# Last block of a two-layer token model: order of its weight preparation, place of its constants' loads, and place of logits, top-two and placing in VectorE's step

### What does this kernel compute?

```python
xn = rms(hidden_states, g1)
q = (xn @ qgroup(w_q).T).reshape(B, S, H, HD).transpose(0, 2, 1, 3)     # 8 heads of 128
k = (xn @ qgroup(w_k).T).reshape(B, S, KVH, HD).transpose(0, 2, 1, 3)   # 2 heads
v = (xn @ qgroup(w_v).T).reshape(B, S, KVH, HD).transpose(0, 2, 1, 3)
k = qgroup(k)
q = q * cos + rot_half(q) * sin
k = k * cos + rot_half(k) * sin
v = qgroup(v)
attn = jax.nn.softmax(causal(q @ k.T / sqrt(HD)))
h = hidden_states + (attn @ v) @ qgroup(w_o).T
hn = rms(h, g2).reshape(T, D)
logits = hn @ w_gate.T
tv, ti = jax.lax.top_k(softmax(logits), 2)                              # two of eight experts
moe = ...                                                               # each token's rows through its two experts
```

### Which lines change?

In `block1_weights` the aggregates and powers are issued ahead of the weights' scales and digits, ScalarE makes the high parts of the first 24 groups before it scales the other 16, and the barrier at the end goes. The constants of the steps are loaded behind the weights. In the steps, VectorE takes the logits one step later (tile t-3) and between the sum of squares and the digits of the keys; pick and placing go with them; GpSimd scatters one step later. TensorE gets one more wait in every fourth step: the ranks of the chunk before must have been read before the logits' products are written beside them in the same bank.

```diff
@@ block1_weights
                 sp.dma_start(st[:, 24:40, :]...).then_inc(loaded, 16)
+                constants(sp)
             def _(dve):
                 for t in range(TILES):
                     v.bn_stats(stats[:, t, :], core.h[:, t, :]).then_inc(s_st, 1)
-                dve.wait_ge(loaded, 80)
-                v.tensor_scalar(g1[:, :], g1[:, :], WS, None, ALU.mult).then_inc(g1_done, 1)
-                qn.vector(dve, 0, st[:, :, :])
                 for t in range(TILES):
                     dve.wait_ge(s_st, t + 1)
                     v.bn_aggr(mv[:, t, :], stats[:, t, :]).then_inc(s_mv, 1)
                 dve.wait_ge(s_mv, TILES)
                 v.tensor_scalar(ve[:, :], mv[:, :, 1], EPS, None, ALU.add).then_inc(s_rms, 1)
+                dve.wait_ge(loaded, 80)
+                v.tensor_scalar(g1[:, :], g1[:, :], WS, None, ALU.mult).then_inc(g1_done, 1)
+                qn.extremes(dve, 0, st[:, :, :], 0)
+                qn.scales(dve, 0)
                 dve.wait_ge(s_pow, 1)
...
                 v.tensor_scalar(ms[:, :], ms[:, :], EPS, None, ALU.add).then_inc(s_rms, 1)
+                dve.wait_ge(qn.s_small.sem, qn.s_small.value(0, 8))
+                for i in range(5):
+                    qn.digits(dve, 0, st[:, :, :], i)
                 dve.wait_ge(s_pow, 2)
...
             def _(act):
-                for g in range(40):
-                    act.wait_ge(qn.s_w3.sem, qn.s_w3.value(0, g // 8))
-                    nc.scalar.activation(st[:, g, :], st[:, g, :], ACT.Copy, scale=qn.s[:, g:g + 1]).then_inc(scaled, 1)
                 act.wait_ge(g1_done, 1)
-                for i, (hi, lo, by, _) in enumerate(moves):
-                    act.wait_ge(bk.full(("m", i)), bk.n_full(0, ("m", i)))
-                    nc.scalar.activation(hi, bk.tile(("m", i))[:, :], ACT.Copy, scale=by).then_inc(s_hi.sem, 1)
+                for groups, parts in ((range(24), range(6)), (range(24, 40), range(6, len(moves)))):
+                    for g in groups:
+                        act.wait_ge(qn.s_w3.sem, qn.s_w3.value(0, g // 8))
+                        nc.scalar.activation(st[:, g, :], st[:, g, :], ACT.Copy, scale=qn.s[:, g:g + 1]).then_inc(scaled, 1)
+                    for i in parts:
+                        hi, by = moves[i][0], moves[i][2]
+                        act.wait_ge(bk.full(("m", i)), bk.n_full(0, ("m", i)))
+                        nc.scalar.activation(hi, bk.tile(("m", i))[:, :], ACT.Copy, scale=by).then_inc(s_hi.sem, 1)
...
-    core.end_phase()
@@ block1
+        def constants(sp):
+            sp.dma_start(stg[:, :, :], a["w_gate_t"].rearrange("(k p) e -> p k e", p=P)).then_inc(loaded, 16)
...
+            pl.load(sp, a)
+            sp.dma_start(dest[:, :], a["destinations"]).then_inc(named, 16)
+            sp.dma_start(zero[:, :], a["padding_rows"]).then_inc(named, 16)
+
+        block1_weights(core, a, wh, wl, woh, wol, mv, rs, rk, rq, constants)
@@ block1, GpSimd
-                    if 0 <= t.k - 8 < TILES:
-                        scatter(t.k - 8)
+                    if 0 <= t.k - 9 < TILES:
+                        scatter(t.k - 9)
@@ block1, VectorE's step
                         nc.vector.tensor_scalar(ms[:, k4], ssq[:, k4], 1 / D, EPS, ALU.mult, ALU.add).then_inc(d_ms.sem, 1)
+                    if d.real():
+                        after(dve, full["g"], d, None, core.vector_waits)
+                        nc.vector.tensor_scalar(top.lg[:, d.k % U, 0:8], bank("g")[:, 0:8], 1 / WS, None, ALU.mult)\
+                            .then_inc(drained["g"].sem, 1)
+                        if d.k % U == U - 1:
+                            after(dve, drained["g"], d)
+                            top.pick(dve, d.k // U)
+                            pl.counted(dve, d.k // U)
+                        if d.k >= U and d.k % U == 1:
+                            placed(d.k // U - 1)
                     if f.real():
                         digits(f)
...
                         minus_max(n, 1)
-                    if c.real():
-                        after(dve, full["g"], c, None, core.vector_waits)
...
-                            placed(c.k // U - 1)
@@ block1, TensorE's step
                         free("g", c)
+                        q = (c.k - 1) // U - 1
+                        if q >= 0 and (c.k - 1) % U == 1:
+                            pe.wait_ge(ranks.drained(q), ranks.n_out(0, q))
```

More of the change, by code:

```diff
@@ L2086, in ffn0_attn1, with block1_weights @@
     core.end_phase()
-def block1_weights(core, a, wh, wl, woh, wol, mv, rs, rk, rq):
+def block1_weights(core, a, wh, wl, woh, wol, mv, rs, rk, rq, constants):
     nc = core.nc
@@ L2250, in block1 @@
         rq = sb("b1_rms_for_queries", [P, TILES], F32)
-        block1_weights(core, a, wh, wl, woh, wol, mv, rs, rk, rq)
         stg = sb("b1_stage_gate", [P, KD, 8], F32)
@@ L2259, in block1 @@
         g2 = sb("b1_g2", [P, KD], F32)
+        dest = sb("b1_destinations", [P, TILES], F32)
+        zero = sb("b1_zero_rows", [P, 2 * RW], F32)
+        top = TopTwo(core, "b1", sb)
+        pl = Places(core, "b1", sb, top, True)
+        pl.tile_expert, pl.tile_at = tile_expert, tile_at
+        loaded = core.sem("b1_loaded")
+        named = core.sem("b1_destinations_loaded")
+        def constants(sp):
+            sp.dma_start(stg[:, :, :], a["w_gate_t"].rearrange("(k p) e -> p k e", p=P)).then_inc(loaded, 16)
+            sp.dma_start(rot[:, :, :], a["rot_b1"]).then_inc(loaded, 16)
+            sp.dma_start(mask[:, :, :], a["unseen"]).then_inc(loaded, 16)
+            sp.dma_start(big[:, :], a["unseen_factor"]).then_inc(loaded, 16)
+            sp.dma_start(g2[:, :], a["g2_columns"]).then_inc(loaded, 16)
+            pl.load(sp, a)
+            sp.dma_start(dest[:, :], a["destinations"]).then_inc(named, 16)
+            sp.dma_start(zero[:, :], a["padding_rows"]).then_inc(named, 16)
+        block1_weights(core, a, wh, wl, woh, wol, mv, rs, rk, rq, constants)
         xn = sb("b1_xn", [P, XN, D], F32)
@@ L2262, in block1 @@
         hr = sb("b1_hn_rows", [P, HR, RW], F32)
-        dest = sb("b1_destinations", [P, TILES], F32)
         xh = sb("b1_xh", [P, 2, KD, P], F16)
@@ L2289, in block1 @@
         r2 = sb("b1_rms2", [P, U], F32)
-        zero = sb("b1_zero_rows", [P, 2 * RW], F32)
         slots = sb("b1_slots", [P, TILES, 2], I32)
-        top = TopTwo(core, "b1", sb)
-        pl = Places(core, "b1", sb, top, True)
-        pl.tile_expert, pl.tile_at = tile_expert, tile_at
         ranks = OneBank(core, "b1_rank", core.psum[7][:, 256:512])
@@ L2303, in block1 @@
         drained = {n: Done(core, f"b1_{n}_drained") for n in at}
-        loaded = core.sem("b1_loaded")
         wh_done = core.sem("b1_wh_done")
@@ L2329, in block1 @@
         s_fill = core.sem("b1_constants_filled")
-        named = core.sem("b1_destinations_loaded")
         gated = core.sem("b1_gate_times_g2")
@@ L2348, in _ @@
             def _(sp):
[L2349 to L2356, removed]
                 sp.wait_ge(named, 32)
@@ L2409, in step @@
                         sin_cos(f, slice(H, H + KVH), d_sink)
-                    if 0 <= t.k - 8 < TILES:
-                        scatter(t.k - 8)
+                    if 0 <= t.k - 9 < TILES:
+                        scatter(t.k - 9)
                 steps(pool, step, AHEAD, BEHIND)
-                for k in range(TILES + BEHIND - 8, TILES):
+                for k in range(TILES + BEHIND - 9, TILES):
                     scatter(k)
@@ L2569, in step @@
                     b, c, n, f, g = t + -1, t + -2, t + 1, t + 2, t + 3
+                    d = t + -3
                     if g.real():
```

### What does the profiler show before the change?

The page is one execution under the profiler, slowest core; times in us unless marked ns, Lnnn a source line. Parts: engine busy times, 40 slices in busy tenths (PEclk is TensorE's granted clock), DMA queues, the critical chain, the costliest instruction groups (busy, mean ns, idle before and its releaser), DMA issues. The chain is left out here.

```text
span 2374.7 us, 51943 instructions
## 1 busy us (share of the span) xinstructions
PE 1738.1 (73%) x17030; PEld 1333.0 (56%) x17031; DVE 1498.4 (63%) x3375; ACT 1353.2 (57%) x3466; POOL 1338.5 (56%) x1496
## 2 busy tenths in 40 slices
PE   3889995554447746785278888888729999999991
PEld 1567674333336634564156565656517888888780
DVE  3777764888976667776677787888523333333335
ACT  2667662466647656664368777778604444444440
POOL 5556455387845478872156777778524544444440
PEclk9999998777769968998599999999959999999995
DMA  4766551613345541202000000000047111111106
GB/s 121 206 165 179 144 154 30 209 51 137 116 170 197 200 157 45 80 23 85 14 1 1 6 19 14 19 19 14 23 162 266 38 42 36 35 40 40 35 27 220
DMA packets 145510, 210.26 MB, mean 89 GB/s; under 512 B 78065, under 2 KB 104817, under 8 KB 139057
## 3 DMA queue, kind: packets, MB, share of 16 engines
q1 hardware_dynamic: 120992, 153.73, 20.4%
q0 software_dynamic: 14496, 39.67, 5.0%
q10 hardware_dynamic: 9840, 14.50, 2.0%
HBM read 110.20 MB, written 97.66 MB: 88 GB/s over the span
## 5 line engine op out<-in xcount | busy, mean ns | idle before, releaser
L2808 POOL TENSOR_TENSOR ex_ul<-ex_u,ex_uh 128x256 f16<-128x256 f32 x273 | 183.4, 672 | 295.0 <-ACT ex_uh L2874 293.5
L2922 DVE SCALAR_TENSOR_TENSOR ex_u<-ex_silu,ex_scales,bank 128x256 f32<-128x256 f32 x273 | 130.9, 479 | 241.7 <-ACT ex_silu L2869 190.2
L2874 ACT CAST ex_uh<-ex_u 128x256 f16<-128x256 f32 x273 | 110.5, 405 | 220.2 <-DVE ex_u L2922 209.3
L988 POOL TENSOR_SCALAR ew_stage<-ew_stage,ew_lowest,ew_highest 128x128 f32<-128x128 f32 x216 | 187.0, 874 | 42.3 <-ACT ew_stage L980 31.3
L2869 ACT ACTIVATE ex_silu<-bank,ex_scales 128x256 f32<-128x256 f32 x273 | 129.1, 473 | 60.7 <-issue 34.0
L219 PE MATMUL bank<-ex_weights,ex_uh 128*128 x546 | 149.0, 273 | 19.8 <-POOL ex_ul L2808 19.7
L2998 PE MATMUL bank<-ex_xh,ex_weights 128*128 128x256 f16 x546 | 150.0, 275 | 18.4 <-issue 16.2
L2999 PE MATMUL bank<-ex_xl,ex_weights 128*128 128x256 f16 x546 | 149.6, 274 | 0.0
L219 PE MATMUL bank<-ex_xh,ex_weights 128*128 128x256 f16 x546 | 149.6, 274 | 0.0
L220 PE MATMUL bank<-ex_xl,ex_weights 128*128 128x256 f16 x546 | 149.4, 274 | 0.0
L221 PE MATMUL bank<-ex_xh,ex_weights 128*128 128x256 f16 x546 | 149.4, 274 | 0.0
(11 more groups left out here) (463 smaller groups left out, 6354.8 us busy)
## 6 DMA issues: line engine op xcount, KB each, us to landing
qr<-a_qr SPq DMA_DIRECT2D x32, 1024.0 KB, 4.9
ew_stage<-in_L_ffn_w SPq DMA_DIRECT2D x24, 896.0 KB, 6.2
wx<-ew_turned SPq DMA_DIRECT2D x8, 2240.0 KB, 10.2
ex_weights<-wx SPq DMA_DIRECT2D x8, 2240.0 KB, 9.1
a_srel<-qr SPq DMA_DIRECT2D x64, 256.0 KB, 4.8
ex_rows<-named_rows ACTq DMA_DIRECT2D x39, 258.0 KB, 2.7
f_xn<-routed_rows SPq DMA_DIRECT2D x39, 256.0 KB, 2.8
expert_rows_out<-f_silu_and_u SPq DMA_DIRECT2D x39, 256.0 KB, 2.3
```

The source lines that it names most:

```text
L988: self.core.nc.gpsimd.tensor_scalar(x, x, self.col(self.lo, j)[:, g:g + 1], self.col(self.hi, j)[:, g:g + 1], ALU.max, ALU.min).then_inc(s ...
L2808: nc.gpsimd.tensor_tensor(ul[:, j % SL, :], uu[:, j % SL, :], uh[:, j % SL, :], ALU.subtract)\
L2922: nc.vector.scalar_tensor_tensor(uu[:, j % SL, :], sil[:, j % SL, :], sc[:, j // FB, FB + j % FB:FB + j % FB + 1], bk.tile(("p", j))[:, MT ...
```

### How fast was the old version?

| what | us |
|---|---|
| median of 3 runs (2383.62 to 2392.12) | 2387.92 |
| profiled execution | 2376.81 |
| its span | 2374.7 |
| weight stage, first statistics to last low part | 1111.94 to 1174.5 |
| first normalised tile of the steps | 1182.72 |
| steps, to the last table on VectorE | 1183 to 1749 |
| four steps (logits at 1610.88 and at 1678.26) | 67.4 |

### What happened to the run time?

The edit saved 1.4% of the run time.

The changed kernel took 2353.03 us (median of 4, 2349.69 to 2358.77) against 2385.89 us, a ratio of 0.9863 with a 95% interval of 0.9845 to 0.988: 32.9 us faster. The span of the profiled execution is 2347.4 us.

What follows compares the result with a forecast made beforehand. The prediction took serial work ahead of the last block and VectorE's step inside it as the places to gain. From 2387.9 us it took 15.5 ahead and 3 in the steps: 2369 us, range 2350 to 2384.

Steps and rivals of the forecast that it cites:

- The weight stage: Ahead of the last block: reordered preparation saves 9.5 us, constants already there some 6 us, together 15.5 us.
- TensorE's wait behind the placing: In the steps: placing delays VectorE's low parts, TensorE waits, and x_and_attention waits 1.67 us for it.
- The holds by GpSimd: Mid step: small VectorE SBUF operations end with GpSimd's instruction, delaying digits and keys; steps gain 3 us in all.
- the gain without holds: In the steps, if nothing else happens: 3 us in four steps of 67.4, 24 us in all.
- The two waits that it named: In the steps, fillable: x_and_attention's 1.67 us for TensorE, and up to 0.8 us of waiting for ScalarE's division.
- slower end: In the steps: holds cost 2.5 us a chunk beyond waits filled, 20 us over eight, giving 2395 us; slower 0.04.
- The wait for ScalarE's division: In VectorE's step: placing after the squares can fill up to 0.8 us of this wait.

### Why the prediction held in direction and undercounted the steps

The kernel became 32.9 us faster (2353.0 us instead of 2385.9), where 18.5 us were forecast (2369 us from the 2387.9 then measured). That lies within the range of 2350 to 2384 us, but near its fast end, and most of the excess came from the steps, where the forecast of 3 us was far too small.

The gain has two independent parts. Ahead of the steps a serial stage lost its waits: with that part of the change alone the kernel took 2369.5 us against 2386.5, 17.0 us less. In the steps, VectorE takes the logits a tile later and in mid step, with the pick and the placing, and no longer ahead of its low parts of the attention output: with that part alone the kernel took 2375.8 us, 10.7 us less. The traces of the kernel before and after show 14.5 us in the steps: 7.9 us from the first to the last addition of the sines and 6.8 us behind it. Which of the moves inside the steps gives the 7.9 us is not one single cause, as told below.

- **The weight stage, 15.5 us foreseen, 17.2 us in the trace: right.** The order of aggregates, powers and digits was to give 9.5 us and gave 10.4; the constants loaded behind the weights and the missing barrier were to give 6 us and gave 6.8 (the first tile came 1.4 us after the last low part instead of 8.2). The two shares are read from the trace; no run took them apart.
- **TensorE's wait behind the placing: there as described, but what its removal gives is open.** The prediction said that the placing ahead of the low parts holds TensorE back, and with it x_and_attention. In the trace before, TensorE stood idle 3.66 us there, its 24 products then ran mostly at 1.2 GHz, and x_and_attention waited 1.67 us; in the changed kernel the idle time is 1.31 us and that wait is gone. With the placing alone put back ahead, the step after it grew from 14.46 us to 15.7 to 16.1, and the kernel took 0.9911 of the time before instead of 0.9863; but there VectorE also waited 1.9 us for TensorE just ahead of the placing, which that run does not separate. And with the pick put ahead too, only the logits in mid step, TensorE stood as long (3.22 us) and four steps still took 65.0 to 65.3 us, like the 65.2 of the changed kernel. The change also gave TensorE a wait that the prediction left out, 2.37 us for the ranks in every fourth step (14.2 us in six); what it costs is open, as no run took that wait alone away.
- **The holds by GpSimd: the mechanism right, what it costs wrong. This is the term that was mis-sized.** The prediction took 3 us in four steps, 24 us in all, as the gain without holds, and let the holds eat all but 3 us of it. (The two waits that it named, 1.67 us and up to 0.8, add up to 2.5 us and not to 3; and its slower end, 15.5 us saved and 20 lost, is 2392.4 us and not 2395.) The holds came as described (1.30, 0.97 and 1.93 us for operations of 0.16 to 0.19 us), but they cost little net: the digits behind them had been held by the same GpSimd instructions before and now were not (0.69 us each instead of 1.69 and 1.64), so VectorE was busy just 1.2 us more in four steps. With the placing the step grew by 0.24 us, with the pick by 0.6 us. The pick may have lost more by them, though the runs do not separate the holds from the pick's later start: ahead of the low parts its step took 15.63 us, in mid step 17.0.
- **The gain without holds was overstated too.** With logits, pick and placing just behind the low parts, where holds took at most 0.15 us of them (VectorE's masking 0.19 us, the gates' product 0.33 instead of 0.18) and no wait is filled, four steps mostly took 64.6 us, some 1.7 us less than the mean of 66.3 before and not 3. The placing took 3.7 us there, against 4.4 before and 7.2 in the changed kernel. The wait for ScalarE's division was not worth filling: that kernel waited for it longest of all, 36.9 us, and its four steps were the shortest.
- **The last steps (the drain) were left out.** There nothing covers a wait: before, VectorE stood 5.12 us for logits, then did the placing, then stood 5.03 us for an attention output that TensorE began late. From the last addition of the sines to the last table the changed kernel took 45.4 us instead of 52.2, nearly half of the steps' gain. Some 3 us of that varies: the same steps behind the old weight stage took 48.6 us there, with the last wait for the attention output 4.31 us instead of 2.66, and TensorE's granted clock over the first 28 us of the drain was 0.89 instead of 0.94. With the placing back ahead of the low parts the stretch took 53.7 us, so here the placing's position did count.
- **The logits' wait was left out as well.** Taking the logits a tile later and in mid step, with pick and placing still ahead of the low parts, shortened the stretch from first to last addition from 496.5 to 487.2 us, as much as the whole change did (489.1). VectorE's waits for the logits, 24.2 us from 1200 to 1700 us before, were gone. That run also moved the pick by a step, so how much of the 9.3 us belongs to the wait itself stays open.

The gains inside the steps do not simply add, as single profiled executions of four kernels show. Starting from the kernel with only the weight stage changed, the time from the first addition of the sines to the last table is 550.3 us; with the logits in mid step (and the pick a step later) 540.8; with the pick in mid step too 547.7; with the placing as well 534.5. In this order the logits' move won 9.5 us, the pick's move cost 7 and the placing's won 13, and each may be off by the 3 us by which the last steps vary.

### What carries over to other kernels?

In a step that every engine runs in a fixed order, ask of each piece of side work what stands behind it: in front of another engine's input it can cost its length and a slower restart of that engine, while where its followers have slack it costs little. Then measure one move at a time: two different orders of the same work took 65 us in four steps here, and one with a single piece moved took 66.4. When a shared resource delays an operation, look at who paid that delay before; a hold that changes owner costs only the difference. And price the fill and the drain of a pipeline by their own rows, since a wait that is covered in the middle is paid in full there.

### What did the runs show of the hardware?

- A VectorE operation on SBUF with four elements a partition took 1.93 us beside a GpSimd instruction of 2.36 us and ended with it; one with PSUM as an input took 0.19 us between two such. GpSimd pays as well: three products that took 5.6 us beside two VectorE operations of 512 elements took 4.8 us beside the small ones.
- After 3.66 us of idleness TensorE's granted clock fell to half 0.5 us after the work had resumed and was back 3.9 us after the first product. After 3.22 us, with the placing put back ahead of the low parts, it had fallen 0.3 us before the work resumed. After 1.31 us it did not fall; after 2.37 us it fell in one kernel and not in another.
- Reading the logits, with pick and placing, behind the digits instead of ahead of them made four steps 20 us longer, because logits and ranks share a PSUM bank with the next tile's turned x: 85.3 us against 65.2.
- The 1112 us of identical program ahead of the last block varied by 14.7 us between profiled executions (1111.9 to 1126.6), half of what the change is worth.
